# Adding the band mask on TensorE, and taking the row maxima of two heads in one VectorE reduction

## The edit

The band mask of step S is now added by TensorE: an identity-by-mask product of 384 columns opens the PSUM accumulation of each head, and the two near products add to it. The four one-bank buffers become two of two banks, each for a pair of heads. VectorE takes the maxima of a pair, 4 x 192 scores in each row, in one `tensor_reduce` instead of four fused add-and-maximum instructions. The reduction negates its result, so the rows of -1 beside the keys become rows of +1. The semaphore top_ready now counts pairs.

```diff
-        near = [m.ps(f"near{k_}") for k_ in range(4)]
+        near = [m.ps(f"near{k_}", (P, 1024)) for k_ in range(2)]
...
-                        pe.wait_ge(top_ready, since(n - len(near) + 1))
-                        b = near[n % len(near)]
+                        pe.wait_ge(top_ready, since(n // 2 - 1))
+                        b = near[n // 2 % 2][:, n % 2 * 512:n % 2 * 512 + 512]
+                        pe.matmul(b[:, 0:QB * KW], ident16[:, :], band16[:, :], start=True, stop=False, skip_group_check=True)
                         for i in range(QB):
                             last = pe.matmul(b[:, i * KW:i * KW + KW], Q[s][0:NEAR, j, i * P:i * P + P],
-                                             K[s][0:NEAR, j, FIRST[i]:FIRST[i] + KW], start=True, stop=True, skip_group_check=True)
+                                             K[s][0:NEAR, j, FIRST[i]:FIRST[i] + KW], start=False, stop=True, skip_group_check=True)
                         last.then_inc(near_filled, 1)
...
-                    if what == "S":
-                        t, j = n // H, n % H
+                    if what == "S" and n % 2:
+                        t, j = n // H, n % H - 1
                         dve.wait_ge(near_filled, since(n + 1))
                         dve.wait_ge(topsplit_step, since((t - 1) * SPLITS))
-                        for i in range(QB):
-                            held = slice(i * KW, i * KW + KW)
-                            last = dve.tensor_tensor_reduce(out=near[n % len(near)][:, held], in0=near[n % len(near)][:, held], in1=band[:, held], scale=1.0, scalar=-3e38,
-                                                            op0=ALU.add, op1=ALU.max, accum_out=top[t % 2][:, i, j:j + 1])
-                        last.then_inc(top_ready, 1)
+                        dve.tensor_reduce(top[t % 2][:, :, j:j + 2].rearrange("p i j -> p j i"),
+                                          near[n // 2 % 2][:, :].rearrange("p (a k) -> p a k", a=2)[:, :, 0:QB * KW]
+                                          .rearrange("p a (i k) -> p a i k", i=QB),
+                                          AX.X, ALU.max, negate=True).then_inc(top_ready, 1)
...
-                pool.memset(ones16[:, :], -1.0).then_inc(ones_ready, 1)
+                pool.memset(ones16[:, :], 1.0).then_inc(ones_ready, 1)
...
-                        pool.wait_ge(top_ready, since(n * H + H))
+                        pool.wait_ge(top_ready, since(n * H // 2 + H // 2))
```

## What the kernel has to compute

```python
# n = 32 sequences, t = 256 positions, H = 8 heads of width d = 8, local_size = 64
q = q.reshape(n, t, H, d)
k = k.reshape(n, t, H, d)
v = v.reshape(n, t, H, d)
scores = jnp.einsum('bqhd,bkhd->bhqk', q, k) / jnp.sqrt(jnp.asarray(d, q.dtype))
idx = jnp.arange(t)
band = jnp.abs(idx[:, None] - idx[None, :]) <= local_size
neg = jnp.asarray(jnp.finfo(scores.dtype).min, scores.dtype)
scores = jnp.where(band[None, None], scores, neg)
attn = jax.nn.softmax(scores, axis=-1)
o = jnp.einsum('bhqk,bkhd->bqhd', attn, v).reshape(n, t, e)
```

## Where the time went without the edit

| what | before |
|---|---|
| median time | 3554.09 us (3553.97 to 3556.53, 3 runs) |
| time of the profiled execution | 3553.97 us |
| its span | 3552.0 us |
| mean granted TensorE clock | 0.961 of full speed |
| TensorE (PE) busy | 3263.7 us, 92% of the span |
| VectorE (DVE) busy | 2399.6 us, 68% |
| ScalarE (ACT) busy | 1955.9 us, 55% |
| GpSimd (POOL) busy | 1965.4 us, 55% |
| near products (L553) of the changed stage run | from 404.1 to 663.2 us |

### One profiled run, no edit

One profiled execution on the slowest core, in us unless ns is written; L12 is line 12 of the kernel. 1 busy time (PEld: TensorE's weight loads), 2 busy tenths in 40 slices (PEclk: granted clock), 3 DMA queues, 4 the chain that ended last, 5 costly groups with the idle time before them and its releaser, 6 DMA issues. The chain is left out here.

```text
span 3552.0 us, 97713 instructions
## 1 busy us (share of the span) xinstructions
PE 3263.7 (92%) x37316; PEld 2274.3 (64%) x37316; DVE 2399.6 (68%) x5262; ACT 1955.9 (55%) x5232; POOL 1965.4 (55%) x2830
## 2 busy tenths in 40 slices
PE   8999599898799999999999999999998688689996
PEld 6777366565477777777777777777776355356665
DVE  5555288534577788788877887787777488434443
ACT  1111166522466677767667677766775377545555
POOL 3333344143466666666666666666666267657774
PEclk9999699998799999999999999999999799889998
DMA  2000455100211111211111112111111456366655
GB/s 84 12 11 6 107 132 127 46 1 1 74 51 49 44 50 53 58 45 51 48 51 54 40 49 57 56 43 51 48 39 31 91 154 168 110 214 209 211 182 228
DMA packets 223124, 278.48 MB, mean 78 GB/s; under 512 B 58548, under 2 KB 186872, under 8 KB 216280
## 3 DMA queue, kind: packets, MB, share of 16 engines
q1 hardware_dynamic: 203340, 237.24, 23.7%
q0 software_dynamic: 18432, 34.96, 2.8%
q10 hardware_dynamic: 908, 0.27, 0.1%
HBM read 162.13 MB, written 125.83 MB: 81 GB/s over the span
## 5 line engine op out<-in xcount | busy, mean ns | idle before, releaser
L2164 PE MATMUL head_ring<-gd_xT,head_w 128*128 128x512 f32 x1024 | 509.0, 620 | 12.7 <-DMA head_w<-gd_w 10.4
L1504 POOL DMA_INDIRECT ytok<-exp_arena,exp_cur x256 | 251.5, 982 | 118.6 <-issue 72.0
L2467 DVE TENSOR_TENSOR head_Xs<-head_bx,head_join 128x512 bf16<-128x512 f32 x320 | 219.9, 687 | 82.2 <-PE head_bx L2205 82.2
L2164 PEld LDWEIGHTS head_ring<-gd_xT,head_w 128*128 128x128 f32 x1024 | 175.7, 191 | 152.5 <-issue 135.8
L2436 DVE SCALAR_TENSOR_TENSOR head_cb_V<-head_ring,head_taps,head_cb_V 128x504 f32<-128x504 f32 (+2 forms) x384 | 263.1, 727 | 2.8 <-ACT head_cb_V L2312 2.8
L2284 PE MATMUL head_by<-head_wo,head_ogT 128*128 128x256 f32 x1016 | 254.9, 394 | 6.6 <-DVE rows_xc L2499 0.2
L2173 PE MATMUL head_ring<-head_w,gd_xT 128*128 128x256 f32 x1024 | 259.8, 397 | 0.0
L2173 PEld LDWEIGHTS head_ring<-head_w,gd_xT 128*128 128x128 f32 x1024 | 186.7, 192 | 32.8 <-issue 0.5
L2284 PEld LDWEIGHTS head_by<-head_wo,head_ogT 128*128 128x128 f32 x1016 | 183.6, 190 | 37.0 <-DVE rows_xc L2499 13.6
L2349 ACT CAST head_Tt<-head_btt 128x512 bf16<-128x512 f32 x320 | 194.4, 607 | 17.5 <-PE head_btt L2213 16.2
L2368 ACT COPY head_U<-head_bu 128x512 f32<-128x512 f32 x256 | 137.4, 589 | 109.8 <-PE head_bu L2249 109.8
(11 more groups left out here) (366 smaller groups left out, 9242.3 us busy)
## 6 DMA issues: line engine op xcount, KB each, us to landing
xbuf<-head_blank SPq DMA_DIRECT2D x64, 552.0 KB
exp_arena<-xbuf SPq DMA_DIRECT2D x64, 552.0 KB, 5.2
head_gi<-scan SPq DMA_DIRECT2D x64, 256.0 KB
ytok<-head_blank SPq DMA_DIRECT2D x64, 256.0 KB
exp_arena<-ytok SPq DMA_DIRECT2D x14, 1024.0 KB, 13.0
moe_w<-moe_w SPq DMA_DIRECT2D x32, 384.0 KB, 3.3
cb_Q<-qd SPq DMA_DIRECT2D x45, 192.0 KB
cb_K<-kd SPq DMA_DIRECT2D x45, 192.0 KB
```

Source lines behind the costliest of these rows:

```text
L1504: pool.indirect_dma_start(ytok, bass.IndirectOffsetOnAxis(ap=cur[i % AHEAD][s][:, b:b + 1], axis=0), y[i % RESULTS][s][:, b, :], None, bou ...
L2164: last = pe.matmul(b[:, :], w[:, c, FEAT[what]], xT[:, c, n % UNITS * N:n % UNITS * N + N], start=c == 0, stop=c == DC - 1)
L2467: dve.tensor_tensor((Ti if a == 0 else Xs)[:, :, :], bx[:, :].rearrange("p (q i) -> p q i", i=SEQ), join[:, a, :].unsqueeze(1).broadcast_t ...
```

## Timing with the edit

Change in run time: +0.85%.

The changed kernel takes 3579.9 us (median of 5 runs, 3577.17 to 3589.98) against 3554.09 us: ratio 1.0085, 95% interval [1.0072, 1.0099]. The ratio is worth 30 us, the two medians differ by 26. Eighteen runs of the changed kernel are on record; all lie between 3577.17 and 3589.98 us, and their median, 3583.8 us, is again 30 us above the kernel before. Its profiled execution has a span of 3581.8 us, against 3552.0.

The account below looks back on a forecast made before the run. The prediction took TensorE to bound the banded cross-attention stage, with VectorE close behind. Its terms, 41 - 5 - 6 = +30 us, gave 3584 us, range 3568 to 3600, with chance 0.88 of slower.

Parts of the forecast that it names:

- TensorE paces this stage: Banded cross-attention, about 404 to 700 us: TensorE works 39.63 of 40 us, VectorE 35.85, so TensorE sets the pace.
- The saving on VectorE: VectorE's row maxima: four passes (1.30 us a pair) become one reduction of about 0.91 us, removing 49 us, uncounted.
- The price of the columns: TensorE's score step: 384 more columns a head, 0.16 us over 256 heads, 41 us; first 28 heads may hide 5.
- What comes back: TensorE starts that VectorE's lateness delays, some 0.4 us of each tile's sixteen heads, may come back: 6 us.
- The way to a faster kernel: If VectorE's maxima pace the stage, the 49 us shed outweigh the columns: near 3540 us; chance 0.06.

## Review

### Why the prediction was right, and which of its terms were not

**Main cause: TensorE paces this stage, and the change gives it 384 more columns for each head.** In the stage, step S computes a head's near scores, from which VectorE takes the maxima; step C computes the scores of the head 28 places behind again, for ScalarE's exponential. The kernel got slower by 0.85% [0.72, 0.99], some 30 us by the ratio and 26 by the medians, as forecast (3584 us, 3568 to 3600; measured 3579.9). With everything changed except the band product on TensorE, the kernel took 3554.67 us, ratio 0.9999. With only the band product added and VectorE's work left as it was, it took 3584.66 us, ratio 1.0075. With the product cut to 256 columns and put behind the near products it took 3572.69 us, and with the product twice 3618.87 us. Time follows the columns; all the rest of the change is worth at most some 3 us (0.9999 has the interval [0.9990, 1.0008]), and 1.9 us by the traces of the stage. The Trainium skill, "TensorE: Matmul & The Clock Gate", section "Back-to-back issue gap", gives the gap of an isolated product at full clock as its column count / 2.4 ns plus 2.5 ns, which makes an estimate of 162.5 ns for 384 columns; the traces agree, with starts 0.16 to 0.17 us apart at a granted clock of 1.00. For a stream of weight loads and products the same section gives less, some 131 ns at 512 columns; this kernel's stream doesn't agree, as its 384 columns already take 0.16 us or more, and the measurement decides.

**The saving on VectorE is real and worth next to nothing.** The forecast put it at 49 us and counted none of it, as the engine already waits. The maxima went from 166.0 to 122.2 us, so 44 us: a reduction of 768 elements took 955 ns, not 0.91 us, because scaling 1219 ns by 768/1024 shrinks a fixed part as well. The two sizes, 1218 and 955 ns in the changed kernel, differ by 263 ns for 256 elements, 1.03 ns each, which leaves some 165 ns for the instruction itself. By the Trainium skill, "VectorE: DVE Perf Modes", section "The perf-mode tier table", `tensor_reduce` has only its 1x mode, and its section "Specifications" gives VectorE 0.96 GHz, which makes an estimate of 1.04 ns an element at one element a cycle; the 1.03 ns of the trace agree. VectorE's wait for TensorE's near products rose from 38.1 to 75.1 us, and with this saving alone the kernel stayed at its old time (ratio 0.9999): that wait is where most of the saving went.

**The price of the columns (forecast: 0.16 x 256 = 41 us, less 5 for the first heads).** This held. The first step C starts at 438.3 us before and 438.4 us after, so the first 28 heads hide all but 0.1 us of their products. The other 228 have about 0.16 us each to pay, 36 us; the second copy of the product cost them 35.7 us by the trace, and 1.0 us more on the first 28.

**What comes back (forecast: 6 us, from starts that VectorE's lateness delays, some 0.4 us a tile).** Here the step named the wrong source, and the size was low. Behind the first step C, the first 384 columns cost 27.3 us in the stage and the next 384 cost 35.7, so 8.4 us came back of the first and not of the second. VectorE's load had little part in it. With its work shortened and no column added, the kernel's time didn't move (0.9999) and the last S came 1.9 us earlier; with the columns added and its work as long as ever, the last S started at 690.4 us, against 690.6 in the changed kernel. The waits of the kernel before, 420 to 660 us, have a line that comes to 0.4 us a tile (what waited, what ended it, us in total, times, longest):

```profile
PEld cb_near L553 <- DVE cb_top L660: 5.0, 13, 0.5
```

It is TensorE's weight load that waits there, 5.0 us in 13 times, and the spacing of the tiles shows that these waits set no pace. A tile is sixteen heads. Step ct (a tile's last product) of two successive tiles, with VectorE's work shortened and no column added:

```profile
499.08 0.70 PE L613 MATMUL cb_misc<-cb_gated,cb_xa_wct 128*128 128x256 f32 x2
...
515.06 0.70 PE L613 MATMUL cb_misc<-cb_gated,cb_xa_wct 128*128 128x256 f32 x2
```

In the kernel before:

```profile
499.83 0.70 PE L613 MATMUL cb_misc<-cb_gated,cb_xa_wct 128*128 128x256 f32 x2
...
515.80 0.70 PE L613 MATMUL cb_misc<-cb_gated,cb_xa_wct 128*128 128x256 f32 x2
```

In the kernel after:

```profile
507.88 0.70 PE L614 MATMUL cb_misc<-cb_gated,cb_xa_wct 128*128 128x256 f32 x2
...
525.82 0.70 PE L614 MATMUL cb_misc<-cb_gated,cb_xa_wct 128*128 128x256 f32 x2
```

With the saving alone a tile takes 15.98 us, before 15.97 and after 17.94. No cost of the pair buffers and gain of the saving cancel there: in these middle tiles each kind of step starts as long after its neighbour in the one kernel as in the other, within 0.01 us a tile. What the columns filled was time in which TensorE waited for a result that another engine was still computing, however promptly it had begun. The tile grew by 1.97 us for sixteen products, which by their starts (four slots of TensorE in 0.66 us) take 0.165 us each, 2.64 in all. So 0.67 us of waiting was filled in each tile. With the product twice a tile takes 20.47 us, 2.53 more: there is little left to fill. The timeline of the kernel before, TensorE and ScalarE:

```profile
500.53 0.33 PE L574 MATMUL cb_score<-cb_band,cb_ident 128*128 128x384 bf16 x1
...
501.06 0.99 ACT L636 ACTIVATE cb_prob<-cb_score 128x384 f32<-128x384 f32 x2 [1.42 <-PE cb_score L576]
...
501.36 0.33 PE L553 MATMUL cb_near<-cb_K,cb_Q 72*128 72x192 bf16 x2
501.70 0.32 PE L574 MATMUL cb_score<-cb_band,cb_ident 128*128 128x384 bf16 x1
```

The C product at 501.70 should follow at 501.53. It needs the score bank that the exponential of the head of 500.53 frees; that exponential runs from 501.06 and takes 0.49 us, to 501.55. The heads come every 0.50 us and an exponential takes 0.49, so ScalarE is as tight as TensorE in these runs of heads; the busy row doesn't show the gap, because the modelled end of the product at 501.36 (0.33 us) covers it. Two more C steps of that tile are late by 0.08 us each; one of them is at 510.27, 0.24 us behind its neighbour:

```profile
510.03 0.33 PE L553 MATMUL cb_near<-cb_K,cb_Q 72*128 72x192 bf16 x2
510.27 0.34 PE L574 MATMUL cb_score<-cb_band,cb_ident 128*128 128x384 bf16 x1
```

A second place is step sort, which puts a tile's heads in order:

```profile
505.61 0.33 PE L576 MATMUL cb_score<-cb_Q,cb_K 75*128 75x192 bf16 x2
...
506.11 0.83 PE L599 MATMUL cb_misc<-cb_oraw,cb_perm 128*64 128x256 f32 x5 [0.17 <-DVE cb_V L669]
```

It starts 0.50 us after its neighbour. It waits for VectorE to add the bias to the values (line 669, cb_V), which frees the bank that sort writes: two additions of 286 ns each, with only one head's S and C to hide them. VectorE comes from its maxima just in time for them: they start 0.67 us after the values' products do, and they start no sooner where VectorE's work is shorter. In the kernel after:

```profile
514.48 0.33 PE L577 MATMUL cb_score<-cb_Q,cb_K 75*128 75x192 bf16 x2
514.82 1.08 PE L600 MATMUL cb_misc<-cb_oraw,cb_perm 128*64 128x256 f32 x8
```

Here it is 0.34 us. The head in between now takes 0.66 us instead of 0.50 and hides that much more. The third is step wo (the output projection), whose bank ScalarE's copy of the turned maxima frees. It starts 0.27 us after its neighbour before, and its second product comes 0.05 us late too:

```profile
512.56 0.33 PE L576 MATMUL cb_score<-cb_Q,cb_K 75*128 75x192 bf16 x2
...
512.83 0.67 PE L607 MATMUL cb_misc<-cb_o,cb_xa_wo 128*128 128x256 f32 x2
```

After, it is 0.17 us:

```profile
522.33 0.33 PE L577 MATMUL cb_score<-cb_Q,cb_K 75*128 75x192 bf16 x2
522.50 0.62 PE L608 MATMUL cb_misc<-cb_o,cb_xa_wo 128*128 128x256 f32 x2
```

Together, 0.17 + 2 x 0.08 for the exponentials, 0.16 for sort and 0.10 + 0.05 for wo are 0.64 us of the 0.67 us a tile that came back. The sums agree, but the causes are read from the timelines and the order of the waits in the code; no run changed ScalarE's work alone.

VectorE's lateness is seen at the end of the stage, where sort has less ahead of it. In the kernel before, the values' products of the last tile but one start at 631.75 us and the additions 1.28 us after them, as VectorE still has maxima and a layer norm to do; sort waits 0.79 us for them:

```profile
633.03 0.49 DVE L669 TENSOR_TENSOR cb_V<-cb_misc,cb_bv 128x128 f32<-128x128 f32 x2
...
633.67 0.87 PE L599 MATMUL cb_misc<-cb_oraw,cb_perm 128*64 128x256 f32 x6 [0.79 <-DVE cb_V L669]
```

With VectorE's work shortened and no column added, these products start at 631.00 us, the additions 0.67 us after them, and sort waits 0.18 us:

```profile
631.67 0.49 DVE L668 TENSOR_TENSOR cb_V<-cb_misc,cb_bv 128x128 f32<-128x128 f32 x2 [0.82 <-PE cb_misc L538]
...
632.30 1.05 PE L599 MATMUL cb_misc<-cb_oraw,cb_perm 128*64 128x256 f32 x7 [0.18 <-DVE cb_V L668]
```

The same happens in the last tile (0.78 us against 0.17). That is 1.2 us of the 1.9 us by which the last S came earlier with the saving alone, and all that VectorE's lateness is seen to cost, where the forecast had 6.

**The way to a faster kernel (forecast: 3540 us if VectorE's maxima set the pace, chance 0.06)** did not come about: VectorE's shorter work alone left the kernel at a ratio of 0.9999, and the last S of the stage 1.9 us earlier.

### What to carry to other kernels

Here, moving work from an engine at 90% to one at 99% cost what it added there, less the waits that the new work filled, and the 44 us that it saved returned 2 us at most by the traces. Read the pace from the starts of successive products, for modelled ends hide waits of up to 0.17 us, and price added columns by the starts of an equal product that the trace already holds. A wait that vanishes under new work need not be the wait for the engine that was relieved: take the relief alone and the load alone before giving it a name.

### What the runs showed that was not expected

ScalarE, busy 25.13 of 40 us in the kernel before, held TensorE up in places: where heads follow each other without another step between, its 0.49 us an exponential stand against 0.50 us a head. An engine with a third of its time free can still be the tighter one for three heads in a row.
